# Read-out as one set of eight small tiles, tile sums in the dense ring, and the embedding by units of time

### What does this kernel compute?

```python
h = silu(patches @ W1 + b1) @ W2 + b2
x = layernorm(h) * in_norm_g + in_norm_b
for l in range(4):
    xn = layernorm(x) * ln_g[l] + ln_b[l]
    x_inner, res = split(xn @ in_proj_w[l].T)
    x_inner = silu(x_inner)
    for c in range(2):
        x_inner = silu(causal_dwconv(x_inner, conv_w[l, c], conv_b[l, c]))   # 4 taps
    dt_raw, Bm, Cm = split(x_inner @ x_proj_w[l].T)                          # 1, 16, 16
    dt = softplus(dt_raw * dt_proj_w[l][:, 0] + dt_proj_b[l])
    for t in range(36):                                                      # A = -(1..16)
        hs = hs + dt[t] * (hs * A + x_inner[t] * Bm[t])
        y[t] = (hs * Cm[t]).sum(-1)
    y = layernorm(y + x_inner * D[l]) * mamba_ln_g[l] + mamba_ln_b[l]
    x = x + (y * sigmoid(res)) @ out_proj_w[l].T
a = gelu(x @ op1_w.T + op1_b) @ op2_w.T + op2_b + h
h = layernorm(h + a)
h = layernorm(h + q8(h) @ q8(ffn_weight).T + ffn_bias)
```

### What was edited?

The read-out of both groups becomes one set of eight matmuls, each with 64 rows and 24 columns, once per chunk, into two banks; the product is one instruction of twice the width. The tile sums go through the dense ring, all of a tile's chunks in one item (`ysum`), and `prod_y` holds two chunks. The embedding is done by units of 12 steps, the later units' parts further down the list. The first two units have tables of their own for their places, and all other places are new numbers. `kt` and `yw` are loaded by four transfers instead of two.

```diff
-MQ = 48
+MQ = 6
...
-E_SEQS = [(0, 11), (11, 22), (22, 32)]
-
-
-
-
-SCAN_AT = {"read": (-1.73, -1.23, -0.43, -0.1, 2.75, 3.64, 4.75, 5.31),
-           "step": (-1.12, -0.65, -0.14, 1.46, 3.05, 4.55, 4.95, 5.72), "aload": (-1.61, -1.06, 1.27, 2.78),
-           "uload": (-1.28, -0.97, 1.18, 4.78)}
-
-
-POST_AT = {"yload": (-4.49, -4.01, -3.13), "ybeg": (-2.3, -3.12, -1.8), "yend": (-3.46, -1.75, -3.1),
-           "ystat": (-3.51, -1.87, -2.99), "yrstd": (-2.13, -1.33, -2.19), "ynorm": (-2.45, -0.82, -2.09),
-           "yturn": (-1.53, -0.57, -1.33), "gate": (0.09, -0.69, -0.7), "outp": (0.82, 0.41, 0.35),
-           "xrstd": (0.87, 2.0, 0.34), "xnorm": (1.78, 2.21, 0.55), "xturn": (4.08, 4.44, 0.99), "w_post": (0.88,)}
-
...
-FIRST = 2.69
-
-HEAD_AT = {"hxt": -6.96, "hop1": -4.02, "hop2": -1.21, "hrstd0": -1.7, "hquant": 2.1, "hqt": 7.63, "hffn": 11.33,
-           "hrstd1": 15.44, "hout": 16.21}
-HEAD_GAP = 3.06
-EMB_AT = {"rowst": -4.07, "hid": -7.11, "erstd": -5.8, "enorm": -3.89, "xrstd": -1.34, "xnorm": 2.23, "xturn": 3.64}
-EMB_TILE = 2.63
-EMB_FROM = {0: -26.04, 3: -13.99, 6: -7.86}
+E_STEPS = SEQ // UNITS
+
+
+
+
+SCAN_AT = {"read": (-1.72, -0.71, 3.0, 5.27), "step": (-1.61, -1.25, -0.64, 0.79, 3.53, 3.96, 5.53, 5.64),
+           "aload": (-2.9, -1.84, 2.32, 3.57), "uload": (-2.13, -1.26, 0.88, 3.59)}
+
+
+POST_AT = {"yload": (-4.54, -2.67, -5.12), "ysum": (-4.28, -2.38, -3.05), "ystat": (-4.44, -2.4, -3.13),
+           "yrstd": (-3.79, -1.26, -2.45), "ynorm": (-3.21, -0.47, -2.05), "yturn": (-1.65, -0.32, -1.78),
+           "gate": (-1.07, -0.22, -1.77), "outp": (1.57, 0.6, -0.65), "xrstd": (1.81, 1.86, -1.73),
+           "xnorm": (2.35, 2.11, 1.21), "xturn": (3.01, 3.43, 1.39), "w_post": (1.24,)}
+
...
+PRE0_AT = {"hist": (-25.01,), "inx": (-23.99, -22.66, -22.49, -20.83), "conv0": (-23.36, -22.44, -22.24, -20.67),
...
+PRE1_AT = {"hist": (-18.94,), "inx": (-19.05, -16.55, -15.46, -14.05), "conv0": (-16.08, -15.43, -14.97, -13.11),
...
+LOAD0_AT = {"aload": (-7.51, -7.31, 1.22, 1.24), "uload": (-6.78, -2.56, 3.29, 4.5)}
+
+HEAD_AT = {"hxt": -9.0, "hop1": -1.56, "hop2": 1.16, "hrstd0": 5.93, "hquant": 7.99, "hqt": 15.18, "hffn": 17.61,
+           "hrstd1": 23.73, "hout": 23.12}
+HEAD_FROM = {"tile": (-1.77, -0.35, 5.41, 10.09, 13.38, 17.55, 21.96, 26.52, 31.05)}
+EMB_AT = {"emb": -17.17, "hidden": -15.4, "rowst": -10.42, "hid": -13.2, "erstd": -13.13, "enorm": -9.87, "xrstd": -10.45,
+          "xnorm": -6.86, "xturn": -4.44}
+EMB_TILE = 1.91
+EMB_FROM = {0: -23.74, 3: -12.95, 6: -3.22}
...
+        for j in range(KP):
+            at(t + EMB_AT["emb"] + 0.15 * j if k else -60, "emb", k, j)
+        for m in range(KH):
+            at(t + EMB_AT["hidden"] + 0.1 * m if k else -59, "hidden", k, m)
         if k == 0:
-            for j in range(KP):
-                at(-60, "emb", j)
-            for j in range(2 * len(E_SEQS)):
-                at(-59, "hidden", j)
             at(t + EMB_AT["rowst"], "rowst")
...
-        t = 8 * unit(l, i) - (0 if l or i else FIRST)
-        for kind, times in PRE_AT.items():
+        t = 8 * unit(l, i)
+        for kind, times in (PRE_AT if t > 8 else PRE1_AT if t else PRE0_AT).items():
...
-        for gp in range(2):
-            if c:
-                at(t + SCAN_AT["read"][2 * k + gp], "read", l, c, gp)
-            if c < CH:
+        if c:
+            at(t + SCAN_AT["read"][k], "read", l, c)
+        if c < CH:
+            for gp in range(2):
                 at(t + SCAN_AT["step"][2 * k + gp], "step", l, c, gp)
         if c < CH:
-            at(t + SCAN_AT["aload"][k], "aload", l, c)
-            at(t + SCAN_AT["uload"][k], "uload", l, c)
+            loads = SCAN_AT if t else LOAD0_AT
+            at(t + loads["aload"][k], "aload", l, c)
+            at(t + loads["uload"][k], "uload", l, c)
...
-            elif kind == "ybeg":
-                if c:
-                    at(first + times[c % UTILES], kind, l, c)
...
-IN_BANK = ("rowst", "hid", "xturn", "inx", "ing", "projn", "crep", "brep", "xnat", "yturn", "outp",
+IN_BANK = ("rowst", "hid", "xturn", "inx", "ing", "projn", "crep", "brep", "xnat", "ysum", "yturn", "outp",
...
+def n_read(l, c):
+
+    return CH * l + c
...
-        readout = ctx.enter_context(nc.psum_tensor("readout", [P, 512], F32))
-        sums = ctx.enter_context(nc.psum_tensor("sums", [P, 512], F32))
+        readout = ctx.enter_context(nc.psum_tensor("readout", [P, 2, 512], F32))
...
-        kt = part(2 * 2 * DI).rearrange("p (r g d) -> p r g d", r=2, g=2)
+        kt = part(2 * 2 * DI).rearrange("p (r e d) -> p r e d", r=2, e=2)
         state = part(2 * 2 * DI).rearrange("p (g a d) -> p g a d", g=2, a=2)
-        prod_y = part(2 * DI).rearrange("p (g d) -> p g d", g=2)
+        prod_y = part(2 * 2 * DI).rearrange("p (r e d) -> p r e d", r=2, e=2)
         yw = part(3 * DI).rearrange("p (r d) -> p r d", r=3)
...
-            def stack(c, slots, h):
-                return xd[c, slots[0] - STACK:slots[1] - STACK].rearrange("s (j e a g) d -> (s j) e a (g d)", e=2, a=2, g=2)[:, :, h, :]
+            def stack(c, slots):
+                return xd[c, slots[0] - STACK:slots[1] - STACK].rearrange("s (j a e g) d -> (s j) a e g d", a=2, e=2, g=2)
...
-                        sp.dma_start(tstack[32 * h:32 * h + 4 * NA, r].rearrange("p e g d -> p e (g d)"),
-                                     stack(c, A_SLOTS, h)).then_inc(a_in[r], 16)
+                        sp.dma_start(tstack[32 * h:32 * h + 4 * NA, r], stack(c, A_SLOTS)[:, h]).then_inc(a_in[r], 16)
                     if c >= 3:
-                        sp.wait_ge(read_done, n_read(l, c - 2, 1))
+                        sp.wait_ge(read_done, n_read(l, c - 2))
                     elif l:
-                        sp.wait_ge(read_done, n_read(l - 1, CH - c % 2, 1))
+                        sp.wait_ge(read_done, n_read(l - 1, CH - c % 2))
                     if l == 0 and c < 3:
                         sp.wait_ge(ones_done, 1)
-                    for h in range(2):
-                        a = 64 * h
-                        sp.dma_start(kt[a:a + 8 * NK, c % 2].rearrange("p g d -> p (g d)"),
-                                     xd[c, K_SLOTS[0] - STACK:K_SLOTS[1] - STACK].rearrange("s (b a g) d -> (s b) a (g d)", a=2, g=2)[:, h, :]
-                                     ).then_inc(k_in[c % 2], 16)
+                    for x in range(4):
+                        sp.dma_start(kt[32 * x:32 * x + 4 * NK, c % 2],
+                                     stack(c, K_SLOTS)[:, x // 2, :, x % 2]).then_inc(k_in[c % 2], 16)
...
-                for gp in range(2):
-                    sp.dma_start(yw[64 * gp:64 * gp + 64, k % 3, :],
-                                 yd[TS * c:TS * c + TS].rearrange("t (x g) d -> t g x d", g=2)[:, gp]).then_inc(yw_in[k % 3], 16)
+                for x in range(4):
+                    sp.dma_start(yw[32 * x:32 * x + 32, k % 3, :],
+                                 yd[TS * c:TS * c + TS].rearrange("t (y x) d -> t y x d", x=4)[:, :, x]).then_inc(yw_in[k % 3], 16)
...
-                    k, m = divmod(item[1], KH)
-                    a, e = E_SEQS[k]
-                    act.wait_ge(emb_full, item[1] + 1)
-                    if item[1] == 0:
+                    _, i, m = item
+                    n = KH * i + m
+                    act.wait_ge(emb_full, n + 1)
+                    if n == 0:
                         act.wait_ge(emb_in, 5 * 16)
-                    nc.scalar.activation(h1T[:, m].rearrange("p (t q) -> p q t", q=SEQS)[:, a:e],
-                                         emb_ps[item[1]][:, 0:(e - a) * SEQ].rearrange("p (q t) -> p q t", t=SEQ), ACT.Silu,
-                                         bias=b1_sb[:, m:m + 1]).then_inc(emb_done, 1)
+                    nc.scalar.activation(
+                        h1T[:, m, UT * i:UT * i + UT].rearrange("p (t q) -> p q t", q=SEQS),
+                        emb_ps[n][:, 0:UT].rearrange("p (q t) -> p q t", t=E_STEPS), ACT.Silu,
+                        bias=b1_sb[:, m:m + 1]).then_inc(emb_done, 1)
...
-                    j = item[1]
-                    pe.wait_ge(patch_in[j], 32)
-                    for n, o in enumerate(emb_ps):
-                        k, m = divmod(n, KH)
-                        a, e = E_SEQS[k]
-                        mm = nc.tensor.matmul(o[:, 0:(e - a) * SEQ], w1_sb[:, j, P * m:P * m + P], patch[:, j, a * SEQ:e * SEQ],
+                    _, i, j = item
+                    if i == 0:
+                        pe.wait_ge(patch_in[j], 32)
+                    steps = patch[:, j].rearrange("p (q t) -> p q t", t=SEQ)[:, :, E_STEPS * i:E_STEPS * i + E_STEPS]
+                    for m in range(KH):
+                        mm = nc.tensor.matmul(emb_ps[KH * i + m][:, 0:UT], w1_sb[:, j, P * m:P * m + P], steps,
                                               start=(j == 0), stop=(j == KP - 1))
                         if j == KP - 1:
                             mm.then_inc(emb_full, 1)
...
```

(149 more changed lines are left out.)

60 lines of the change are left out of this document (33 added, 27 removed).

### Where does the old version spend its time?

One profiled execution on the slowest core, in us unless ns is written; L12 is line 12 of the kernel. 1 busy time (PEld: TensorE's weight loads), 2 busy tenths in 40 slices (PEclk: granted clock), 3 DMA queues, 4 the chain that ended last, 5 costly groups with the idle time before them and its releaser, 6 DMA issues.

```text
span 858.9 us, 13009 instructions
## 1 busy us (share of the span) xinstructions
PE 737.6 (86%) x3887; PEld 338.4 (39%) x3887; DVE 709.2 (83%) x1158; ACT 536.8 (62%) x985; POOL 569.1 (66%) x732
## 2 busy tenths in 40 slices
PE   7676768999998999989999999899899898898782
PEld 4444413334334344353343343433533434223361
DVE  5477718989989889889799898898897988987687
ACT  0374585867868877777677778677777876113231
POOL 0274883885987968868869778599688785312233
PEclk9985769999999999999999999999999999899996
DMA  8100593883965847848739468668395594686011
GB/s 289 56 26 13 121 222 95 198 222 82 222 178 130 210 107 176 216 122 207 210 82 216 114 163 217 169 145 228 94 211 142 118 234 119 139 225 148 7 38 56
DMA packets 59785, 128.06 MB, mean 149 GB/s; under 512 B 9812, under 2 KB 15236, under 8 KB 59204
## 3 DMA queue, kind: packets, MB, share of 16 engines
q1 hardware_dynamic: 59716, 127.23, 58.8%
HBM read 74.48 MB, written 52.72 MB: 148 GB/s over the span
## 4 chain that ended last, share of the span: by engine, by line
PE 27%; POOL 26%; DVE 21%; ACT 10%; issue 8%; SPq 5%; DMA 2%; POOLq 0%; DVEq 0%; ACTq 0%
POOL pads L633 13%; POOL xi L633 4%; POOL late L648 4%; DVE late L1331 4%; PE dense_ps L911 3%; PE readout L949 3%; PE decay L963 3%; PE dense_ps L1007 3%; ACT prods L766 2%; SPq L519 2%; PE sums L988 2%; PE dense_ps L901 2%; DVE xs L1242 2%; PE dense_ps L927 2%; ACT pads L758 1%
## 5 line engine op out<-in xcount | busy, mean ns | idle before, releaser
L766 ACT ACTIVATE prods<-pads,par_sb 128x384 f32<-128x384 f32 x276 | 156.6, 608 | 25.0 <-POOL xi L633 16.6
L901 PE MATMUL dense_ps<-xT,win_sb 128*128 128x384 f32 x384 | 151.2, 521 | 20.2 <-ACT gate_sb L739 10.5
L633 POOL TENSOR_TENSOR pads<-pads,prods 128x384 f32<-128x384 f32 x138 | 149.4, 1083 | 28.6 <-ACT prods L766 15.5
L633 POOL TENSOR_TENSOR xi<-xi,prods 128x384 f32<-128x384 f32 x138 | 138.1, 1011 | 13.9 <-ACT prods L766 0.5
L1335 DVE TENSOR_TENSOR late<-inject,late 128x1024 f32<-128x1024 f32 x88 | 107.8, 1225 | 9.2
L974 PE MATMUL inject<-late,lu 28*64 28x512 f32 x768 | 111.0, 649 | 1.6 <-DVE late L1335 0.5
L1331 DVE SCALAR_TENSOR_TENSOR late<-decay,late 128x1024 f32<-128x1024 f32 x88 | 106.8, 1214 | 5.0 <-PE decay L963 4.6
L901 PEld LDWEIGHTS dense_ps<-xT,win_sb 128*128 128x128 f32 x384 | 67.7, 194 | 102.7 <-DVE xs L1289 23.7
L949 PE MATMUL readout<-late,lq 128*48 128x512 f32 x384 | 106.5, 630 | 0.8 <-DVE late L1321 0.7
L963 PE MATMUL decay<-late,cst_sb 24*64 24x512 f32 x704 | 100.2, 640 | 7.0 <-DVE late L1331 4.9
L648 POOL TENSOR_TENSOR late<-gate_sb,late 128x512 f32<-128x512 f32 x36 | 63.9, 1774 | 57.7 <-ACT late L814 57.6
(11 more groups left out here) (165 smaller groups left out, 1370.2 us busy)
## 6 DMA issues: line engine op xcount, KB each, us to landing
xd<-xs SPq DMA_DIRECT2D x48, 448.0 KB, 6.6
late<-xd SPq DMA_DIRECT2D x96, 224.0 KB
xd<-xs SPq DMA_DIRECT2D x48, 384.0 KB, 6.1
late<-xd SPq DMA_DIRECT2D x88, 192.0 KB
yd<-xs SPq DMA_DIRECT2D x48, 192.0 KB, 4.8
late<-yd SPq DMA_DIRECT2D x72, 128.0 KB, 4.2
late<-xd SPq DMA_DIRECT2D x88, 96.0 KB
win_sb<-w_in SPq DMA_DIRECT2D x4, 1024.0 KB, 7.2
```

Source lines behind the costliest of these rows:

```text
L633: nc.gpsimd.tensor_tensor(acc, acc, by_time(prods[:, m % CRING, :]), ALU.add).then_inc(added, 1)
L766: nc.scalar.activation(prods[:, m % CRING, :], pads[:, v, c, SEQS * k:SEQS * k + UT], ACT.Copy, scale=par_sb[:, l % 2, w + k:w + k + 1]).t ...
L901: mm = nc.tensor.matmul(dense_ps[:, b, 0:UT], win_sb[:, k, o:o + P], xT[:, k, UT * i:UT * i + UT], start=(k == 0), stop=(k == KH - 1))
```

### How fast was the old version?

| | before |
| --- | --- |
| median of 3 runs | 859.8 us (858.45 to 862.25) |
| the profiled execution's own time | 860.68 us |
| its span | 858.9 us |
| TensorE busy (PE) | 737.6 us, 86% |
| VectorE busy (DVE) | 709.2 us, 83% |
| ScalarE busy (ACT) | 536.8 us, 62% |
| GpSimd busy (POOL) | 569.1 us, 66% |
| chain that ended last, by engine | PE 27%, POOL 26%, DVE 21%, ACT 10% |

### What did the forecast say?

In the layers TensorE was taken as fullest with VectorE hard behind, so spared TensorE time returns only in part. 859.8 less 24 us for the layers and 9 for the start gave 827 us, range 808 to 849.

### Faster or slower?

Run time went up by 1.1%.

The changed kernel took 870.35 us (median of 4 runs, 866.99 to 881.58) against 859.12 us before (4 runs, 856.75 to 862.25): a ratio of 1.0109, interval 1.0076 to 1.0143. It is 1.1% slower, where 827 us was predicted.

What follows compares the result with a forecast made beforehand.

Steps and rivals of the forecast that it cites:

- eight small tiles run side by side: Read-out: a new set of eight matmuls takes 1.2 to 1.4 us, sparing TensorE some 40 to 48 us.
- the product would take 59 us: VectorE's product: 48 of twice the width at 1225 ns, 59 us against 65.5, sparing VectorE 6.7 us.
- the start would be 9 us shorter: Start: a third of the embedding first and own places for two units take 9 us off.
- half of TensorE's spared time was to come back: Layers: VectorE, near full, keeps them from falling by all of TensorE's 45 us; 24 us taken off.
- The rival that was named: Layers: eight tiles don't overlap, over 2.2 us a set; ring sums hold up projections; 870 us; slower 0.07.
- the end: Head, at the kernel's end: left at no change.

### Why was the prediction wrong?

**What was right.** That eight small tiles run side by side: 1.22 us a set, with 1.2 to 1.4 foreseen, so that TensorE was spared 48 us. That the product would take 59 us: 58.5. That the start would be 9 us shorter: 10.6. These terms held, and what was worked out from them did not.

**What failed first: places were taken as free.** The prediction priced the operations of the change and put the places that the new tables give to the old ones at nothing. The main cause of the measured loss is one of those places, and it costs 12 to 13 us. The item `cb`, five tiny VectorE operations, went from behind `zed` to behind the first `xnat`, where GpSimd makes its delta products. In the unit that was looked at, each of the first two stands there until the GpSimd instruction beside it ends; over all units the first, of 32 columns, took 1337 ns on the average where 181 ns are enough. With this item alone put back the changed kernel took 857.2 us against 870.4: the whole loss of 11.2 us. The other way round, with this item alone moved to the collision, the kernel before went from 858.4 to 893.1 us. There the three products took 13 us more, so VectorE's own wait is the smaller part of it: it then comes late to the next `xnat`, whose bank is one of the two that TensorE turns through. In the 8 units of the layers that were compared, TensorE waited 3.3 us for that release in the kernel before, 14.4 us in the changed one, and 6.5 us with the item put back.

**What failed second, and is the largest part of the miss: half of TensorE's spared time was to come back.** The prediction took 24 us from 45. With the item put back, 11 units of the layers still took 1 us more than before in place of some 22 less. VectorE is the engine that a unit waits for (416.7 us busy of 467.3 in 8 units before), and TensorE's spared time turned into something worse than idle time: the granted clock fell. In the kernel before, cutting half the read-out matmuls to 16 columns (37.6 us less busy time for them) with no place changed made it slower, 873.0 against 858.4 us, with the clock down from about 0.94 to 0.92. In the changed kernel the clock was 0.95 in the layers where it had been 0.99. One group of eight records of 384 columns, at full clock, and the same group in the changed kernel show what that is. First the kernel before, then the changed one:

```profile
433.28 2.85 PE L919 MATMUL dense_ps<-xi,wxc_sb 128*128 128x384 f32 x8
```

```profile
484.04 4.41 PE L921 MATMUL dense_ps<-xi,wxc_sb 128*128 128x384 f32 x8
```

The second went mostly at the lower of the clock's two levels, 1.2 GHz in place of 2.4 (the granted clock from 484.0 to 488.5 us is 0.64), and VectorE's operation that writes `lq` waits for just this group. That the clock is a cause and not merely a sign of waiting is what giving TensorE work that computes nothing was to show, in places where it costs next to no time: columns hidden under the weight loads of the small projection and one matmul in a wait of 1.1 us a unit. With that and `cb` put back the kernel took 844.2 us, against 857.2 without it; the mean clock rose from 0.912 to 0.939, and the time at the lower clock in 470 us of the layers fell from 48 to 20 us. Its 8 units took 453.5 us, 13.8 less than in the kernel before, where two thirds of the 24 us would be 16: with the clock kept, most of the predicted gain of the layers is there. That is one execution, the fastest of four, and some 5 of the 11 us by which its 8 units are shorter than without the idle work are VectorE's own busy time (414.3 to 409.3 us), which need not be the clock's doing. In the changed kernel as it stands the same idle work gave 5.6 us (864.7 against 870.4, clock 0.906 to 0.925), while the trace of one execution, with 41 us at the lower clock in the layers against 44, does not show them there. The two pieces of idle work were not tried one by one. Among 44 executions of eight kernels, within a kernel, 0.01 of clock went with 5.2 us. From 0.943, the mean of the executions before, to 0.906, that would be some 19 us; this last is a correlation, and part of it may be waits that lower the clock and cost time by themselves.

The Trainium skill, "TensorE: Matmul & The Clock Gate", section "What's actually happening", says that the throttled state is the default and that activity releases it; the idle work agrees with it (0.912 to 0.939), and what the runs here add is that a cheaper group of matmuls can lower the clock (0.94 to 0.92 when the read-out was cut, with no place changed).

**The rival that was named.** Tiles that don't overlap, and sums in the ring, would have given 870 us. The number came out by luck, for neither reason did: a set takes 1.22 us, and VectorE's wait for the tile sums in 8 units of the layers fell, from 10.5 us to 5.3. TensorE's wait ahead of the projections there rose from 6.0 to 14.4 us, but with `cb` put back it was 6.5, so the sums account for 0.5 us of it at most.

**The sum, as the runs have it.** With `cb` back, the profiled execution against that of the kernel before: start -10.4 us, the next three units +3.6, the next eight -2.6 (464.7 against 467.3), behind the last `lu` +8.2; together -1.2, and -1.9 by the medians (857.2 against 859.0). `cb` in its new place adds 13, which makes the 11.2 us of loss. Against the prediction, the start held, the layers' 24 us did not come, `cb` is 13 and the end is 8, both of them put at nothing.

**What stays open.** The 8.2 us behind the last `lu` (134.8 against 126.6). The head's places are not shown to be the reason: the old ones in the changed kernel gave 876.7 us. The granted clock of that part is 0.83 with `cb` back, 0.88 before; whether that is cause or sign, and what the other places there and the four loads in place of two do, was not taken apart. The ring's tile sums and the loads were not tried by themselves, and the new places as a whole could not be: with the old tables of the layers and the head around the new read-out and ring, the engines wait for each other in a circle and the kernel does not end.

### What carries over to other kernels?

When a change comes with a new order, look first for small VectorE operations on two SBUF operands that now stand beside long GpSimd instructions, above all ahead of an operation that frees a PSUM bank: the pair's times in the timeline tell it at once (equal ends, a tiny shape with over 1 us). Before counting spared TensorE time as gain, ask which engine a unit waits for and read the granted clock of the stretch; if TensorE is not the one, the spared time can lower the clock and cost more than it gives. Where the clock has dropped, work that computes nothing, hidden under weight loads or in known waits, is a cheap trial: here 13 us of 857 in one kernel and 5.6 of 870 in the other.

### What did the runs show of the hardware?

A kernel got slower when half of one of its groups of matmuls was cut to 16 columns: 858.4 to 873.0 us, with the tile sums, unchanged, going from 91.4 to 108.2 us of busy time and from 657 to 699 ns a record. Three times the columns in matmuls of 33 columns with a weight load each cost nothing that the trace shows (288 ns a record against 287). The clock fell without any long gap ahead of it: in the changed kernel TensorE's longest wait in 470 us of the layers was 2.1 us, and 44 us of them were at the lower clock. Ahead of one fall, at 480.4 us, TensorE had been at the small projection (33 columns a matmul, a weight load each) from 477.9 us on, and in the 10 us before the fall it waited nowhere over 0.5 us. And a VectorE product of 32 columns can take 1.7 us, ten times its 0.18, when GpSimd's 1024-column product runs beside it.
